# A local-attention convolution block on one core: probabilities stored and loaded earlier, and each engine's work of a unit put into groups

## Chip, cores, metric

One core of one Trainium2 chip runs the whole kernel. The metric is the device time of one execution in microseconds (us); the times quoted are medians of several runs.

## The reference, cut to what matters

The input x is (2, 256, 256, 256): image, row, column, channel. It is normalised over 32 groups of 8 channels, goes through an outlook-attention layer with window 3 and stride 2, and is added to the layer's output.

```python
xn = group_norm(x)                                # 32 groups of 8 channels
a  = mean_2x2(xn) @ attn_w.T + attn_b             # 128*128 windows, 8 heads * 9 * 9
a  = softmax(a * scale, axis=-1)                  # over the 9 taps q
v  = einsum('blpi,poi->blpo', unfold3x3(xn), Wp)  # each tap p has its own 256x256 weights
o  = einsum('bnlpq,bnlqd->bnlpd', a, v)           # 9x9 mixing in each window and head
y  = fold3x3(o) @ proj_w.T + proj_b               # overlapping windows are added up
out = x + y
```

All of it is float32. The products for v are made from split operands: x and the weights are each a high part plus a remainder (type fp32r), and three of the four products of parts are summed.

## The kernel before, in words

After a statistics pass over both images, the kernel walks over 256 units (128 for each image). A unit is one column of 128 windows. Its work is a pipeline over several units, written by hand as one `step(t)` for each engine; units in flight are told apart by ring slots (t mod 2 or mod 3), and semaphores count what is done. Most steps are the bodies of two hardware loops of 20 turns, 6 steps in each turn.

What is done for one unit, in the order of the data:

- `load_x` (L263, SyncE, SP): two DMAs of raw x. `less_mean` (L329, GpSimd, POOL) subtracts the mean (L334). `x_hi` (ScalarE, ACT, L550) makes the high part, `x_lo` (VectorE, DVE, L666) the remainder.
- `load_slab`, `sum_slab` (POOL, L340, L345, L347), `transpose_slab` (TensorE, PE, L486), `pool_out` (ACT, L580): the 2x2 mean, transposed.
- `logits` (PE, L450): 8 fp32 matmuls. `softmax_in` (DVE, L674 to L685): bias, maximum over the taps, subtraction. `exp` (ACT, L573). `softmax_out` (DVE, L691 to L701): sum, reciprocal, multiplication.
- `store_probs` (SP, L275): the probabilities to a scratch in HBM. `load_probs` (SP, L286): 14 DMAs that read them back with the nine taps on partitions, into one of two slots of `ag`.
- `v_group` 0 to 4 (PE, L424): the split products, 12 + 6 matmuls over 256 columns and 3 * 6 over 512, into one of two PSUM banks `psv` by turns. Group i waits until the group two places before it is out of its bank. `v_out` 0 to 4 (ACT, L561, L565, L567) scales them out of the bank into `vtok`.
- `move_v` (L231): ten DMAs that regroup v by taps into one of two slots of `vg`, five issued by SP and five by ACT.
- `combine` 0 to 3 (PE, L466): the mixing, fp32 matmuls with 32 weight columns each, 48, 48, 32 and 32 recorded instructions. `psc` has two banks, so piece s waits until `y_out(s - 2)` is done. `y_out` 0 to 3 (DVE, L716, L717) adds them up in `y3`.
- `project` 0 and 1 (PE, L477): 8 fp32 instructions each. Both write the same bank `psp`, so the second waits for `res_add` 0. `res_add` 0 and 1 (DVE, L725) add them to the residual; POOL loads the residual (L360), adds the bias to it (`bias_res`, L367) and stores it (L378).

Every engine and DMA queue runs its list strictly in the order of its `step`. In step t, PE combines unit t, projects t - 1, makes the products of t + 2, the logits of t + 3 and the transposes of t + 4. Before the change PE's order is combine 0, v 0, transposes, combine 1, project 0, v 1, combine 2, logits, combine 3, v 2, project 1, v 3, v 4; SP's is move_v(t + 1), load_probs(t + 1), store_probs(t + 2), load_x(t + 5). POOL's step is load_res(t), less_mean(t + 4), sum_slab(t + 5), load_slab(t + 6), a wait for both res_adds of t - 1, bias_res(t), store_res(t - 1).

The functions that the diff touches:

Of the kernel before, what the change touches and what calls it, by code (L numbers as in the profile page):

```python
# [62 lines left out]
def ring(t, n):  # L63
    return (t if isinstance(t, int) else t.c) % n
# [6 lines left out]
def present(t):  # L71
    return (not isinstance(t, int)) or 0 <= t < NT
# [27 lines left out]
def build(nc, x, conv_wt, attn_wt, attn_b, proj_wt, proj_b, avg_m, ident_m, out):  # L100
    with ExitStack() as ctx:
# [6 lines left out]
        def sem(name):  # L108
            return ctx.enter_context(nc.semaphore(name))
# [86 lines left out]
        s_c = sem("s_combined")  # L196
# [7 lines left out]
        def wait(eng, s, v):  # L204
            if isinstance(v, int) and v <= 0:
                return
            eng.wait_ge(s, v)
# [27 lines left out]
        @block.sync  # L235
        def _(sp):
            sp.dma_start(avgm, avg_m).then_inc(s_w, 16)
            sp.dma_start(wvt, conv_wt.rearrange("(a p) i j o -> p a i j o", p=P)).then_inc(s_w2, 16)

            def stat_tiles(i):  # L240
                for k in range(2):
                    if not (isinstance(i, int) and i == 0):
                        sp.wait_ge(s_bn, 2 * i - 1 + k)
                    n = i % (W // STAT_W)
                    src = x.rearrange("b (a h) w c -> (b a) h (w c)", a=2)[
                        bass.ds((i // (W // STAT_W)) * 2 + k, 1), :, bass.ds(n * STAT_W * C, STAT_W * C)]
                    sp.dma_start(xt[k], src.rearrange("o h f -> (o h) f").rearrange(
                        "h (w c) -> h w c", c=C)).then_inc(s_xt[k], 16)

            stat_tiles(0)  # L250
            sp.dma_start(wa[:], attn_wt.rearrange("(a p) f -> p a f", p=P)).then_inc(s_w, 16)
            sp.dma_start(wp[:], proj_wt.rearrange("(a p) o -> p a o", p=P)).then_inc(s_w, 16)
            sp.dma_start(ab[:], attn_b.partition_broadcast(P)).then_inc(s_w, 16)
            sp.dma_start(pb[:], proj_b.partition_broadcast(P)).then_inc(s_w, 16)
            sp.dma_start(ident[:], ident_m).then_inc(s_w, 16)
            with sp.Fori(1, B * STAT_TILES // 2) as i:
                stat_tiles(i)

            sp.wait_ge(s_st, STAT_DONE)
            sp.dma_start(sstat[:, 0:1], mean_c[0:1]).then_inc(s_std, 16)  # L260
            sp.dma_start(sstat[:, 1:2], rstd_c[0:1]).then_inc(s_std, 16)

            def load_x(t):  # L263
                k = ring(t, 2)
                wait(sp, s_lo, lin(t, 1, -1))
                for a in range(2):
                    src = x_rows[bass.ds(lin(t, 2), 2), a * P:(a + 1) * P, :].rearrange("h w c -> w h c")
                    sp.dma_start(xraw[:, k, a], src).then_inc(s_xl[k], 16)

            def store_probs(t):  # L270

                k = ring(t, 2)
                wait(sp, s_sm, lin(t, SM, SM))
                dst = bass.AP(scr.tensor, ring(t, 3) * SCR + NA, [[NA, P], [1, NA]])
                sp.dma_start(dst, tl[:, k]).then_inc(s_as, 16)  # L275

            def load_probs(t):

                k = ring(t, 2)
                wait(sp, s_as, lin(t, 16, 16))  # L280
                for n in range(GT + 1):
                    lo, hi = max(0, 2 * n - 2), min(GR, 2 * n + 1)
                    at = ring(t, 3) * SCR + n * NA + (lo - (2 * n - 2)) * PF
                    src = bass.AP(scr.tensor, at, [[NF, Q], [GT * NA, NG], [1, (hi - lo) * PF]])
                    dst = ag[Q * n:Q * (n + 1), k, :, lo:hi].rearrange("p g r f -> p g (r f)")
                    sp.dma_start(dst, src).then_inc(s_ag[k], 16)  # L286

            load_x(0)
            load_x(1)
            sp.wait_ge(s_std, 32)  # L290
            with nc.allow_non_contiguous_dma(reason="a few statistics"):
                for b in range(B):
                    for k in range(2):
                        sp.dma_start(cstat[:, b, k, :],
                                     sstat[b, k, 1:C + 1].rearrange("(a c) -> c a", a=2)).then_inc(s_stl, 16)
                    src = bass.AP(sstat.tensor, (2 * b + 1) * (C + 1), [[2, P], [1, 3]])
                    sp.dma_start(vscale[:, b], src).then_inc(s_stl, 16)
            sp.wait_ge(s_zero, ZEROED)
            for k in range(3):
                sp.dma_start(scr[k].rearrange("(p f) -> p f", p=P),  # L300
                             agvg[:, 2 * NG * C:2 * NG * C + SCR // P]).then_inc(s_scr, 16)
            sp.wait_ge(s_scr, 48)

            def step(t):
                if present(t + 1):
                    move_v(sp, t + 1, 0, NG // 2)
                if present(t + 1):
                    load_probs(t + 1)
                if present(t + 2):
                    store_probs(t + 2)  # L310
                if present(t + 5) and not (isinstance(t, int) and t + 5 < 2):
                    load_x(t + 5)

            run(sp, step)

        @block.gpsimd
# [91 lines left out]
        def _(pe):  # L408
# [21 lines left out]
            def v_group(t, i):  # L430
                bank = (ring(t, 2) + i) % 2
                if i == 0:
                    wait(pe, s_lo, lin(t, 1, 1))
                wait(pe, s_vev, lin(t, 9, EV[i - 2]) if i >= 2 else lin(t, 9, EV[3 + i] - 9))
                if i == 0:
                    product(t, bank, 0, 0, 0, 1)
                    last = product(t, bank, 1, 0, 1, 1)
                elif i == 1:
                    last = product(t, bank, 0, 0, 2, 1)
                else:  # L440
                    last = product(t, bank, 0, 1, i - 2, 2)
                last.then_inc(s_vmm, 1)
# [50 lines left out]
            def step(t):  # L493
                here, ahead = present(t), present(t + 2)
                if here:
                    combine(t, 0)
                if ahead:
                    v_group(t + 2, 0)
                if present(t + 4):
                    transpose_slab(t + 4)  # L500
                if here:
                    combine(t, 1)
                if present(t + -1):
                    project(t + -1, 0)
                if ahead:
                    v_group(t + 2, 1)
                if here:
                    combine(t, 2)
                if present(t + 3):
                    logits(t + 3)  # L510
                if here:
                    combine(t, 3)
                if ahead:
                    v_group(t + 2, 2)
                if present(t + -1):
                    project(t + -1, 1)
                if ahead:
                    v_group(t + 2, 3)
                    v_group(t + 2, 4)

# [18 lines left out]
        def _(act):  # L539
# [47 lines left out]
            def step(t):  # L587
                ahead = present(t + 2)
                if present(t + 3):
                    x_hi(t + 3)  # L590
                if present(t + 1):
                    move_v(act, t + 1, NG // 2, NG)
                if ahead:
                    v_out(t + 2, 0)
                if present(t + 4):
                    pool_out(t + 4)
                if ahead:
                    v_out(t + 2, 1)
                    v_out(t + 2, 2)
                if present(t + 3):  # L600
                    exp(t + 3)
                if ahead:
                    v_out(t + 2, 3)
                    v_out(t + 2, 4)

# [3 lines left out]
        def _(dve):  # L609
# [119 lines left out]
            def step(t):  # L729
                here, behind = present(t), present(t + -1)  # L730
                if here:
                    y_out(t, 0)
                if present(t + 3):
                    x_lo(t + 3)
                if here:
                    y_out(t, 1)
                if behind:
                    res_add(t + -1, 0)
                if here:
                    y_out(t, 2)  # L740
                if present(t + 3):
                    softmax_in(t + 3)
                if here:
                    y_out(t, 3)
                if behind:
                    res_add(t + -1, 1)
                if present(t + 3):
                    softmax_out(t + 3)
# [28 lines left out]
```

## Time and profile before

| What | Value |
|---|---|
| median of 3 runs | 5085.02 us (5069.92 to 5087.97) |
| the profiled execution's own time | 5096.31 us |
| span of the profiled execution | 5094.5 us |
| mean granted TensorE clock | 0.996 |
| PE busy | 4476.4 us (88% of the span) |
| DVE, POOL, ACT busy | 70%, 43%, 31% of the span |

In the page's slices PE is busy at 9 tenths or more from the fourth slice on; ahead of them lies the statistics pass. The DMA engines are busy at 7 to 8 tenths throughout the units. Busy shares are means over the whole span; the rows further down say which work lies behind which in one unit. In the trace L12 is line 12 of the kernel. PEld is the weight load of a matmul. An fp32 matmul is recorded as two instructions. A name with q, as SPq, is the sequencer that issues DMAs. A word behind "<-" in square brackets is what ended the idle time ahead of an instruction.

### The profile page before, as it was taken

The numbers are of one execution on the slowest core, as the hardware profiler recorded it, in microseconds if no ns is written. First come the engines' busy times: TensorE is split into PE (matmuls) and PEld (weight loads), VectorE is DVE, ScalarE is ACT, GpSimd is POOL, SyncE is SP. The second block draws the span as 40 slices with busy tenths as digits, with TensorE's granted clock in tenths as the row PEclk, the third lists the DMA queues.
The fourth block names the chain that finished last, engine by engine and source line by source line (L and its number), as shares of the span: only waits on it lengthen the run. The fifth ranks groups of instructions, "written<-read, shape, count | busy, mean of one in ns | idle before, by whom it ended". The sixth has DMA issues, their size and how long they took to land.

```text
span 5094.5 us, 150314 instructions
## 1 busy us (share of the span) xinstructions
PE 4476.4 (88%) x56848; PEld 3590.9 (70%) x56848; DVE 3567.5 (70%) x6996; ACT 1570.7 (31%) x3334; POOL 2187.8 (43%) x1807
## 2 busy tenths in 40 slices
PE   0003999999999999999999999999999999999998
PEld 0002777777777777777777777777777777777776
DVE  7887666666666766666766767667667666776774
ACT  0001333333333333333333333333333333333332
POOL 0002444444444444444444544444444444444443
PEclk9999999999999999999999999999999999999999
DMA  9784777787778877777778877778778777877785
GB/s 360 308 351 161 224 224 226 226 229 228 226 221 228 230 223 221 228 219 228 228 226 230 232 225 226 227 224 229 223 218 229 223 230 228 231 229 225 225 228 166
DMA packets 1000694, 1179.74 MB, mean 232 GB/s; under 512 B 416580, under 2 KB 863944, under 8 KB 995784
## 3 DMA queue, kind: packets, MB, share of 16 engines
q1 hardware_dynamic: 715400, 607.59, 39.8%
q0 software_dynamic: 110656, 402.70, 24.3%
q10 hardware_dynamic: 174080, 160.50, 13.8%
q8 instruction: 534, 8.75, 0.7%
q14 instruction: 24, 0.20, 0.0%
HBM read 627.02 MB, written 220.18 MB: 166 GB/s over the span
## 4 chain that ended last, share of the span: by engine, by line
PE 59%; SPq 21%; DMA 10%; issue 5%; DVE 4%; ACT 1%; DVEq 0%; POOL 0%; ACTq 0%
PE psv L424 23%; PE psc L466 15%; PE psp L477 12%; SPq L286 11%; SPq L231 10%; PE psl L450 8%; DMA agvg<-scr_probs 6%; DMA agvg<-in_x 4%; DVE res L616 2%; ACT vtok L567 1%; PE psx L486 1%; DVE slab L616 1%; DVE slab L623 1%; DVE agvg L652 0%; DVEq L616 0%
## 5 line engine op out<-in xcount | busy, mean ns | idle before, releaser
L466 PE MATMUL psc<-agvg 126*32 126x78 f32 x40960 | 1204.0, 251 | 122.9 <-DMA agvg<-scr_probs 83.9
L466 PEld LDWEIGHTS psc<-agvg 126*32 126x32 f32 x40960 | 962.3, 112 | 416.5 <-issue 375.4
L367 POOL TENSOR_TENSOR res<-res,pb 128x1024 f32<-128x1024 f32 (+1 forms) x256 | 640.4, 2502 | 1331.7 <-DVE res L725 1315.8
L424 PE MATMUL psv<-wvh,xl 128*128 128x256 f32 (+1 forms) x3072 | 1189.9, 387 | 7.9 <-ACT vtok L561 5.6
L424 PE MATMUL psv<-wvl,xh 128*128 128x256 f32 (+1 forms) x3072 | 1038.9, 338 | 18.1 <-issue 18.1
L424 PE MATMUL psv<-wvh,xh 128*128 128x256 f32 (+1 forms) x3072 | 1037.1, 338 | 0.0
L477 PE MATMUL psp<-wp,y 128*128 128x256 f32 x4096 | 996.7, 386 | 2.1 <-DVE res L725 2.1
L565 ACT ACTIVATE vtok<-psv,vscale 128x256 f32<-128x256 f32 x768 | 363.8, 474 | 1692.1 <-PE psv L424 1692.1
L477 PEld LDWEIGHTS psp<-wp,y 128*128 128x128 f32 x4096 | 757.9, 190 | 148.6 <-issue 45.0
L561 ACT ACTIVATE vtok<-psv,vscale 128x256 f32<-128x256 f32 x768 | 338.8, 475 | 1325.6 <-issue 1083.0
L424 PEld LDWEIGHTS psv<-wvh,xl 128*128 128x128 f32 x3072 | 579.5, 189 | 152.3 <-issue 87.2
L725 DVE TENSOR_TENSOR res<-psp,res 128x512 f32<-128x512 f32 (+1 forms) x512 | 353.7, 691 | 465.7 <-PE psp L477 463.1
L424 PEld LDWEIGHTS psv<-wvh,xh 128*128 128x128 f32 x3072 | 579.6, 189 | 89.2 <-issue 19.8
L360 POOL DMA_DIRECT2D res<-in_x x254 | 183.5, 723 | 1045.5 <-DMA out_y<-res 1015.3
L450 PE MATMUL psl<-wa,pooled 128*128 128x324 f32 x2048 | 628.0, 450 | 0.0
L424 PEld LDWEIGHTS psv<-wvl,xh 128*128 128x128 f32 x3072 | 581.1, 189 | 58.5
L693 DVE TENSOR_TENSOR quart<-half 128x144 f32<-128x144 f32 x256 | 601.6, 2350 | 8.8
L716 DVE TENSOR_TENSOR y<-psc,y 128x156 f32<-128x156 f32 x1016 | 294.8, 290 | 401.3 <-PE psc L466 393.8
L674 DVE TENSOR_TENSOR tl<-psl,ab 128x648 f32<-128x648 f32 x256 | 213.2, 833 | 475.5 <-PE psl L450 475.5
L334 POOL TENSOR_TENSOR xraw<-xraw,gmean 128x1024 f32<-128x1024 f32 x256 | 508.8, 1988 | 36.6 <-DMA xraw<-in_x 31.2
L450 PEld LDWEIGHTS psl<-wa,pooled 128*128 128x128 f32 x2048 | 369.1, 190 | 169.4 <-issue 42.9
L717 DVE COPY y<-psc 128x312 f32<-128x312 f32 (+1 forms) x1024 | 429.0, 419 | 10.0 <-PE psc L466 10.0
(70 smaller groups left out, 3973.8 us busy)
## 6 DMA issues: line engine op xcount, KB each, us to landing
agvg<-in_x SPq DMA_DIRECT2D x32, 4096.0 KB, 12.7
slab<-in_x POOLq DMA_DIRECT2D x256, 512.0 KB, 5.6
xraw<-in_x SPq DMA_DIRECT2D x512, 256.0 KB
res<-in_x POOLq DMA_DIRECT2D x254, 512.0 KB, 7.1
out_y<-res POOLq DMA_DIRECT2D x254, 512.0 KB
agvg<-vtok ACTq DMA_DIRECT2D x1024, 126.0 KB
agvg<-vtok SPq DMA_DIRECT2D x1024, 126.0 KB
scr_probs<-tl SPq DMA_DIRECT2D x256, 324.0 KB, 3.4
```

The costliest lines, as they stand in the source:

```text
L231: eng.dma_start(vg[at:at + Q * (hi - lo), k, g], src).then_inc(s_vg[k], 16)
L286: sp.dma_start(dst, src).then_inc(s_ag[k], 16)
L334: nc.gpsimd.tensor_tensor(cols, cols, mean, ALU.subtract).then_inc(s_xm, 1)
L367: nc.gpsimd.tensor_tensor(tile, tile, pb[:].unsqueeze(1).unsqueeze(1).broadcast_to([P, 2, n, C]), ALU.add).then_inc(s_rb, 1)
L424: last = nc.tensor.matmul(psv[:, bank, at * C:(at + n) * C], x_part[:, k, 2 * a + row, first:first + P], w_part[:, a, ki, kj].rearrange("p ...
L450: last = nc.tensor.matmul(psl[:, n, 0:NA // 2], pooled[:, k, a], wa[:, a, n * (NA // 2):(n + 1) * (NA // 2)], start=(a == 0), stop=(a == 1))
L466: last = nc.tensor.matmul(psc[part, s % 2, n // 4, 3 * GR * (g - g0):3 * GR * (g - g0 + 1)], vg[0:KP, k, g, n * HD:(n + 1) * HD], probs[:, n],
L477: last = nc.tensor.matmul(psp[:, n], y3[:, k, a, n, 1 + h * P:1 + (h + 1) * P], wp[:, a], start=(a == 0), stop=(a == 1))
L565: nc.scalar.activation(vtok[:, k, 3 * ki + 2], psv[:, bank, 0:C], ACT.Copy, scale=vscale[:, b, ki:ki + 1]).then_inc(s_vev, 1)
L693: nc.vector.tensor_tensor(quart[:], half[:, 0:2], half[:, 2:4], ALU.add).then_inc(s_sm, 1)
L717: nc.vector.tensor_copy(y3[:, k, :, 1:3, rows], y[:, :, 1:3]).then_inc(s_ye, 1)
L725: nc.vector.tensor_tensor(tile, psp[:, 2 - n:], tile, ALU.add).then_inc(s_ra, 1)
```

## The change

SP's step now begins with store_probs(t + 2), then comes move_v(t + 1), then load_x(t + 5), then load_probs(t + 2) (of the unit that was just stored; before it was load_probs(t + 1)). In the unrolled steps at the ends, load_probs waits for the combine that used the slot; inside the loops load_x's wait, for `x_lo`, stands ahead of it.

On PE the four combines are one group, then follow project 0, the transposes, the logits and project 1, which are all fp32, and then the five groups of split products. ACT takes exp ahead of all five v_outs; DVE takes the four y_outs ahead of x_lo. No instruction is added or removed inside the loops. The hunks below are load_probs and then the steps of SP, PE, ACT and DVE.

```diff
             def load_probs(t):
+                if isinstance(t, int):
+                    wait(sp, s_c, 4 * (t - 1))
                 wait(sp, s_as, lin(t, 16, 16))
...
             def step(t):
+                if present(t + 2):
+                    store_probs(t + 2)
                 if present(t + 1):
                     move_v(sp, t + 1, 0, NG // 2)
-                if present(t + 1):
-                    load_probs(t + 1)
-                if present(t + 2):
-                    store_probs(t + 2)
                 if present(t + 5) and not (isinstance(t, int) and t + 5 < 2):
                     load_x(t + 5)
+                if present(t + 2):
+                    load_probs(t + 2)
...
                 if here:
                     combine(t, 0)
-                if ahead:
-                    v_group(t + 2, 0)
+                    combine(t, 1)
+                    combine(t, 2)
+                    combine(t, 3)
+                if present(t + -1):
+                    project(t + -1, 0)
                 if present(t + 4):
                     transpose_slab(t + 4)
-                if here:
-                    combine(t, 1)
-                if present(t + -1):
-                    project(t + -1, 0)
-                if ahead:
-                    v_group(t + 2, 1)
-                if here:
-                    combine(t, 2)
                 if present(t + 3):
                     logits(t + 3)
-                if here:
-                    combine(t, 3)
-                if ahead:
-                    v_group(t + 2, 2)
                 if present(t + -1):
                     project(t + -1, 1)
                 if ahead:
+                    v_group(t + 2, 0)
+                    v_group(t + 2, 1)
+                    v_group(t + 2, 2)
                     v_group(t + 2, 3)
                     v_group(t + 2, 4)
...
-                if ahead:
-                    v_out(t + 2, 0)
                 if present(t + 4):
                     pool_out(t + 4)
-                if ahead:
-                    v_out(t + 2, 1)
-                    v_out(t + 2, 2)
                 if present(t + 3):
                     exp(t + 3)
                 if ahead:
+                    v_out(t + 2, 0)
+                    v_out(t + 2, 1)
+                    v_out(t + 2, 2)
                     v_out(t + 2, 3)
                     v_out(t + 2, 4)
...
                 if here:
                     y_out(t, 0)
+                    y_out(t, 1)
+                    y_out(t, 2)
+                    y_out(t, 3)
                 if present(t + 3):
                     x_lo(t + 3)
-                if here:
-                    y_out(t, 1)
                 if behind:
                     res_add(t + -1, 0)
-                if here:
-                    y_out(t, 2)
                 if present(t + 3):
                     softmax_in(t + 3)
-                if here:
-                    y_out(t, 3)
                 if behind:
                     res_add(t + -1, 1)
```

## Rows read from the trace of the kernel before

**Rows 1.** Groups by line, 1000 to 3000 us: line, engine, operation, shapes, count | busy, mean ns
```profile
L666 DVE TENSOR_TENSOR xl<-xraw,xh 128x1024 fp32r<-128x1024 f32 x111 | 135.1, 1217 | 0.0
```

**Rows 2.** Chain that ended last, one step: start us, length us, what
```profile
1998.87 3.93 DMA agvg<-scr_probs
...
2002.92 1.37 PE psc L466 x29
2004.29 1.62 PE psv L424 x12
2005.91 0.22 PE psx L486 x2
2006.13 1.31 PE psc L466 x29
2007.44 1.92 PE psp L477 x8
2009.37 0.72 PE psv L424 x6
2010.09 0.90 PE psc L466 x21
2010.98 2.38 PE psl L450 x8
...
2014.26 1.59 PE psv L424 x6
2015.85 1.73 PE psp L477 x8
2017.58 2.78 PE psv L424 x12
```

**Rows 3.** Waits, 1000 to 3000 us: engine line <- releaser: total us, times, longest us
```profile
PE psc L466 <- DMA agvg<-scr_probs: 32.5, 42, 1.8
...
PE psv L424 <- issue: 14.5, 15, 1.8
PE psc L466 <- issue: 12.1, 13, 1.7
```

**Rows 4.** Timeline of SP, the same step: start us, length us
```profile
2002.87 5.65 SPq L231 DMA_DIRECT2D agvg<-vtok  x5
2008.64 6.45 SPq L286 DMA_DIRECT2D agvg<-scr_probs  x14
2015.20 0.36 SPq L275 DMA_DIRECT2D scr_probs<-tl  x1
```

**Rows 5.** Timeline of DVE, the same step
```profile
2007.75 0.47 DVE L717 COPY y<-psc 128x312 f32<-128x312 f32 x1
2009.40 0.69 DVE L725 TENSOR_TENSOR res<-psp,res 128x512 f32<-128x512 f32 x1 [1.18 <-PE psp L477]
...
2013.49 0.83 DVE L674 TENSOR_TENSOR tl<-psl,ab 128x648 f32<-128x648 f32 x1 [1.89 <-PE psl L450]
...
2015.73 0.83 DVE L685 TENSOR_TENSOR tl<-tl,one 128x648 f32<-128x648 f32 x1
```

**Rows 6.** Timeline of ACT, the same step
```profile
2008.58 0.84 ACT L561 ACTIVATE vtok<-psv,vscale 128x256 f32<-128x256 f32 x2 [4.68 <-issue]
...
2016.69 0.74 ACT L573 ACTIVATE tl<-tl 128x648 f32<-128x648 f32 x1
```

**Rows 7.** Timeline of POOL, the same step
```profile
2000.00 2.52 POOL L367 TENSOR_TENSOR res<-res,pb 128x1024 f32<-128x1024 f32 x1 [5.43 <-DVE res L725]
...
2007.99 0.72 POOL L360 DMA_DIRECT2D res<-in_x  x1 [4.79 <-DMA out_y<-res]
...
2012.02 0.72 POOL L347 TENSOR_TENSOR slab<-slab 128x256 f32<-128x256 f32 x1
```

**Rows 8.** Timeline of POOL and DVE at the start of the units
```profile
454.93 1.98 POOL L334 TENSOR_TENSOR xraw<-xraw,gmean 128x1024 f32<-128x1024 f32 x1
455.98 2.02 DVE L666 TENSOR_TENSOR xl<-xraw,xh 128x1024 fp32r<-128x1024 f32 x1 [2.72 <-ACT xh L550]
```

## The prediction, made before the changed kernel had run

> **What bounds the kernel now.** I read the page first: PE is the busiest engine, and its units fill nine tenths of the span. A mean over the span does not say what sets the end, so I went to one step of the loop in the chain that ended last [rows 2]. The reader should see that from 2002.92 to 2020.36 us the chain is PE's list and nothing else: combine 0, v 0, transposes, combine 1, project 0, v 1, combine 2, logits, combine 3 (which the rows leave out and which is as long as combine 2), v 2, project 1, v 3 and v 4. That is 17.44 us. Ahead of it stands a transfer of probabilities of 3.93 us [rows 2]: in some steps PE is done first and waits for the two moves of SP, 5.65 us for five move_v DMAs and 6.45 us for fourteen loads [rows 4], plus the landing. So two chains of nearly one length run side by side.
>
> The mean step is 2000 / 111 = 18.0 us [rows 1]. The waits explain it [rows 3]: PE waits 32.5 us in 111 steps for probabilities, 0.29 a step, and 14.5 + 12.1 us, 0.24 a step, for "issue", in which no semaphore is late. 17.44 + 0.29 + 0.24 = 17.97.
>
> **The change part by part.**
>
> *Regrouping on PE: what goes.* The combine works with 32 weight columns, everything else with 128. The rows price a passage between the two. A combine of 48 takes 1.31 us and one of 32 takes 0.90, so an instruction costs 0.41 / 16 = 0.026 us and 160 cost 4.1; the four pieces as they stand take 1.37 + 1.31 + 0.90 + 0.90 = 4.48, so going in costs about 0.1 each time [rows 2]. Coming out: v 0 with 12 matmuls takes 1.62 us right behind a combine, while v 1 with 6 of the same takes 0.72 behind a projection, so 0.18 is lost; project 0 behind a combine takes 1.92, project 1 behind v takes 1.73, 0.19 lost; v 2 behind a combine takes 1.59, v 3 and v 4 together 2.78, 0.20 lost [rows 2]. The logits behind a combine should lose as much; I estimate 2.18 of the 2.38. A round trip is thus about 0.29 us, there are four in a step, and one stays: 3 * 0.29 = 0.87 us go, and PE's own work is 16.57 us. Bounds: 0.6 (coming out alone is saved) to 1.1 (the logits lose more). Between fp32 and split products the rows show no loss (project 0 to v 1, v 2 to project 1), so the new border at project 1 is priced at nothing, bounds -0.1 and 0.1.
>
> *Four combines in a row.* Combine 2 needs y_out 0, combine 3 needs y_out 1. y_out ends at 2008.22, which is 0.78 after its combine ended at 2007.44 [rows 2, 5]. From the step's start: combine 0 ends at 1.37, combine 1 at 2.60, combine 2 would end at 3.42. y_out 0 is done at 2.15, in time; y_out 1 at 3.38, and with some 0.1 for the way back (an estimate) combine 3 starts at 3.48 and ends at 4.44 (a held 48 took 1.37, sixteen fewer 0.41 less) instead of 4.24. Cost 0.2, bounds 0 and 0.4.
>
> *Split products last: a new wait.* This is the term that decides. All five v_outs on ACT now stand behind exp(t + 3), which needs softmax_in(t + 3), which needs the logits of this same step. PE makes v 0 and v 1 without them, since the two banks are free; v 2 needs bank 0 back, that is v_out 0. The chain from the step's start: combine 3 ends at 4.44, project 0 at 6.36, transposes at 6.58, logits at 8.76. softmax_in started 0.13 after the logits ended, and ran from 2013.49 to 2016.56, 3.07 us; exp started 0.13 later and takes 0.74; v_out 0 takes 0.84 [rows 2, 5, 6]. So 8.89, 11.96, 12.09, 12.83, 13.67, and v 2 may start at about 13.8. PE's cover in that time is project 1 (1.73), v 0 (1.44) and v 1 (0.72): it is through at 12.65. Counted in PE's own terms the unheld step would be 16.57 + 0.2 = 16.8; held, it is 13.8 plus three groups of 1.39 plus 0.1 into the combine, 18.0. The hold is about 1.2 us a step, bounds 0.8 and 1.6 (each of the four hand-overs may be 0.1 off). v 3 needs v_out 1, v 4 needs v_out 2; each has a group of 1.39 between, against 0.84 and a hand-over, so they are not held.
>
> *SP's queue.* Nothing is issued more: one store (0.36), five move_v (5.65), two x loads, fourteen probability loads (6.45) [rows 4]. The store moves ahead of move_v, whose own wait, for v_out 4, comes later than the softmax that the store waits for; behind the store only move_v is queued, and it has the whole step to land. load_x now stands behind move_v alone, waits for x_lo (near 6.3) and holds the fourteen loads behind it; these leave from about 8 to 15 and are needed one whole step after the step's end. So the 0.29 a step for probabilities goes; bounds 0.2 and 0.35. Each move is covered by nearly a step of slack and costs nothing itself.
>
> *DVE and POOL.* y_outs ahead of x_lo make x_lo later (5.1 to 6.3), which only load_x and the next step's v see. res_add 0 is done near 7.1, project 1 wants it at 8.76. softmax_out waits for exp, and ends near 18.1, against y_out 0 of the next step at 19.4: 1.3 us of slack. bias_res follows res_add 1, which now stands right behind softmax_in.
>
> A rule that speaks against this place of x_lo: at the start of the units x_lo took 2.02 us, when less_mean was running beside it (454.93 to 456.91), against 1.22 in the loop, where POOL is idle then [rows 1, 8]. It ended 1.09 after less_mean did, so it stood still until then. The Trainium skill (SBUF — State Buffer, section "SBUF: two separate sides") says that a VectorE operation with two SBUF inputs and a GpSimd operation that reads SBUF exclude each other for a whole instruction; this trace agrees. By that rule the new place costs what rival C below works out; by the loop's own rows it would cost nothing. I take nothing, as DVE has some 1.5 us ahead of softmax_in.
>
> *Sum.* 18.0 + 0.24 of "issue", which the change does not touch, is 18.24 us against 18.0: 0.22 * 256 = +56 us. The profiled execution took 5096 us, 11 more than the median of 5085; 5096 + 56 = 5152, and 5141 as a median. I say 5140. The bounds of the terms add to some 0.4 us a step either way (a longer front delays the logits as well, so a smaller saving and a larger hold add up): 5040 to 5245.
>
> **The rivals.**
>
> *A, the forecast:* the hold at v 2 takes the place of the passages and waits that go.
>
> *B, faster:* PE's cover reaches as far as the softmax chain. This decides if the chain from the end of the logits to v 2 is under 3.9 us instead of 5.0, or if ACT gets v_out 0 out early. Then the step is 16.8 + 0.24 = 17.0, 1.0 * 256 = 256 us less: 4830; a hold half as long gives about 4985. For it: before, no wait of PE for ACT is among these rows, and the passages are certain to go. Against it: the parts of the chain are single durations that hardly depend on the order.
>
> *C, slower still:* x_lo is shut out by POOL. From the start of bias_res to the end of sum_slab is 2000.00 to 2012.74, 12.74 us [rows 7]; started behind res_add 1 at 12.7, it ends 7.5 us into the next step. If x_lo must wait for that end, the round x_lo 1.22, res_add 0.69, softmax_in 3.07, res_add 0.69, POOL 12.74 is 18.4 us long and sets the step [rows 1, 5, 7]: 18.4 + 0.24, +0.64 * 256 = 164 us, 5250. It decides once DVE does not get in between POOL's operations. Against it: POOL's transfers may land faster in their new place, and sum_slab's two operations leave a gap. The page named above gives the exclusion; the length of the round is this trace's.
>
> *D, the passages stay:* if the loss belongs to every group's start rather than to the change of width, nothing of 0.87 is saved: 18.9 + 0.24, 5370. Against it, project 0 to v 1 shows no loss.
>
> **How the numbers follow.** A has 0.60, B 0.22, C 0.13, D 0.05. About 0.5%, 25 us, is what a measurement can tell from no change: 5060 to 5110. Of A, 0.37 lies above, 0.15 inside, 0.08 below; B is faster but for 0.02; C and D are slower. So faster 0.28, same 0.17, slower 0.55. The range 5020 to 5245 holds A, the near edge of B and part of C, and leaves out about 0.2. As signs are mixed: A's own range is 5040 to 5245.
>
> **What would show it.** In the profile after: no wait of combine for probabilities; combines as one stretch of 4.2 to 4.6 us; one wait for L561 (v_out 0) ahead of v 2 in every step, 0.8 to 1.6 us, which before did not occur; exp right behind softmax_in and v_out 0 right behind exp. I am wrong if that wait is missing or short (B), if x_lo takes 2 us or more in most steps and softmax_in starts late (C), or if a projection behind the transposes or v 0 behind project 1 is as slow as behind a combine (D).

## The result: slower by 6.2%, and the profile after

The changed kernel takes 5398.43 us (median of 4 runs, 5380.58 to 5407.99) against 5084.88, a ratio of 1.0619 with a 95% interval of 1.0583 to 1.0654. Forecast were 5140 us and a range of 5020 to 5245. The direction was right, the size was not: 313 us instead of 55.

The first lines of the profile page of the kernel after:

```profile
span 5399.1 us, 150328 instructions
## 1 busy us (share of the span) xinstructions
PE 4412.4 (82%) x56848; PEld 3661.0 (68%) x56848; DVE 3684.4 (68%) x6996; ACT 1601.6 (30%) x3334; POOL 2313.7 (43%) x1807
```

PE does the same 56848 matmuls and is busy 64 us less than before. It idles some 370 us more. Where, the chain that ended last shows, first in a step in the middle of a turn of the loop, then where a turn ends (start us, length us, what; to be read beside [rows 2]):

```profile
2005.72 2.60 PE psc L468 x67
...
2009.10 0.97 PE psc L468 x23
...
2010.38 1.93 PE psp L479 x8
2012.30 0.22 PE psx L488 x2
2012.52 2.18 PE psl L452 x8
2014.70 1.73 PE psp L479 x8
2016.43 2.13 PE psv L426 x18
...
2018.94 0.47 ACT vtok L557
...
2019.46 4.43 PE psv L426 x18
2023.89 2.59 PE psc L468 x61
...
2037.32 4.43 PE psv L426 x18
2041.76 4.39 issue
2046.15 1.84 PE psc L468 x40
2047.98 2.49 issue
2050.47 3.52 PE psc L468 x102
2053.99 1.92 PE psp L479 x8
```

The first step takes 2023.89 - 2005.72 = 18.17 us; the forecast had 18.0. Two projections at 1.93 and 1.73, logits at 2.18, one wait for ACT ahead of v 2: it is the forecast step. Then, where PE branches back to the top of its loop, two gaps named "issue" of 4.39 and 2.49 us stand ahead of and inside the combine. Counted in the trace from one start of combine 0 to the next, over all 40 turns, the first step of a turn takes 21.93 us on average, the sixth 21.39, the four between 18.0 (called the steady step below).

The waits, 1000 to 3000 us, which is 104 steps (engine line <- releaser: total us, times, longest us; to be read beside [rows 3]):

```profile
PE psc L468 <- issue: 113.2, 47, 5.2
PE psv L426 <- ACT vtok L557: 92.7, 104, 0.9
...
PE psp L479 <- DVE res L719: 1.4, 2, 1.3
```

The wait for probabilities is gone from the list. "issue" is 113.2 / 104 = 1.09 us a step, where it was 0.24. The wait for v_out 0 comes once in each of the 104 steps, 0.89 us.

The idle stretch has a second price. Busy times by stretch around the end of that turn (the columns after POOL are PE's granted clock, the DMA share and GB/s):

```profile
2036.00:2041.50 5.50, 4.61 (x22) 3.52 (x20) 5.12 (x7) 3.31 (x8) 3.05 (x2) 1.00 0.80 223
2041.50:2046.00 4.50, 0.26 (x2) 0.00 (x0) 0.03 (x1) 1.84 (x3) 2.91 (x3) 1.00 0.61 165
2046.00:2048.00 2.00, 1.84 (x56) 1.55 (x56) 0.02 (x1) 0.00 (x0) 1.74 (x2) 0.69 0.96 313
2048.00:2050.50 2.50, 0.03 (x4) 0.03 (x4) 0.69 (x2) 0.00 (x0) 0.00 (x0) 0.50 0.89 279
2050.50:2054.00 3.50, 3.50 (x105) 3.24 (x105) 1.26 (x4) 0.00 (x0) 0.00 (x0) 0.56 0.13 36
```

After 4.4 us without matmuls the granted clock falls to 0.50, which is the lower of its two levels (1.2 of 2.4 GHz), and most of the combine runs at it: 1.84 + 3.52 = 5.36 us on the chain. In the step above the whole group takes 4.66 us, its waits for y_out included, so beside the gaps this turn loses some 0.7 us more. The mean clock is 0.969 after and was 0.996.

### The profile page after: what moved, and what is told of

Its sections match the earlier page's. It is cut to its first block, busy times and chain, and to the rows that moved or that the text cites. A ratio compares the mean times of both kernels' runs of the same rounds, so it can differ in the third digit from the quotient of the medians.

```text
span 5399.1 us, 150328 instructions
## 1 busy us (share of the span) xinstructions
PE 4412.4 (82%) x56848; PEld 3661.0 (68%) x56848; DVE 3684.4 (68%) x6996; ACT 1601.6 (30%) x3334; POOL 2313.7 (43%) x1807
## 4 chain that ended last, share of the span: by engine, by line
PE 74%; issue 9%; DVE 9%; DMA 4%; ACT 3%; DVEq 0%; ACTq 0%; POOL 0%; SPq 0%; POOLq 0%
PE psv L426 29%; PE psc L468 19%; PE psp L479 15%; PE psl L452 10%; DMA agvg<-in_x 4%; ACT vtok L557 3%; DVE y L711 2%; DVE res L610 1%; DVE tl L679 1%; DVE tl L668 1%; PE psx L488 1%; DVE slab L610 1%; DVE half L671 1%; DVE slab L617 1%; DVE quart L673 0%
## 5 line engine op out<-in xcount | busy, mean ns | idle before, releaser
L468 PE MATMUL psc<-agvg 126*32 126x78 f32 x40960 | 1162.1, 261 | 274.4 <-issue 251.2
L468 PEld LDWEIGHTS psc<-agvg 126*32 126x32 f32 x40960 | 1021.6, 118 | 445.3 <-issue 368.8
L426 PE MATMUL psv<-wvh,xl 128*128 128x256 f32 (+1 forms) x3072 | 1114.5, 363 | 237.7 <-ACT vtok L557 237.7
L369 POOL TENSOR_TENSOR res<-res,pb 128x1024 f32<-128x1024 f32 (+1 forms) x256 | 606.0, 2367 | 1203.3 <-DVE res L719 1203.3
L685 DVE TENSOR_TENSOR half<-tl 128x288 f32<-128x288 f32 x256 | 655.2, 2559 | 57.9 <-ACT tl L569 57.9
L576 ACT ACTIVATE pooled<-psx,pbias,pscale 128x128 f32<-128x128 f32 x512 | 206.7, 454 | 1584.7 <-PE psx L488 1470.9
L452 PE MATMUL psl<-wa,pooled 128*128 128x324 f32 x2048 | 604.0, 438 | 0.0
L342 POOL DMA_DIRECT2D slab<-in_x x256 | 185.6, 725 | 900.5 <-PE psx L488 441.6
L561 ACT ACTIVATE vtok<-psv,vscale 128x256 f32<-128x256 f32 x768 | 365.0, 475 | 642.3 <-PE psv L426 642.3
L569 ACT ACTIVATE tl<-tl 128x648 f32<-128x648 f32 x256 | 190.9, 746 | 1095.7 <-DVE tl L679 1095.7
```

What stands on the lines that cost most here:

```text
L369: nc.gpsimd.tensor_tensor(tile, tile, pb[:].unsqueeze(1).unsqueeze(1).broadcast_to([P, 2, n, C]), ALU.add).then_inc(s_rb, 1)
L426: last = nc.tensor.matmul(psv[:, bank, at * C:(at + n) * C], x_part[:, k, 2 * a + row, first:first + P], w_part[:, a, ki, kj].rearrange("p ...
L452: last = nc.tensor.matmul(psl[:, n, 0:NA // 2], pooled[:, k, a], wa[:, a, n * (NA // 2):(n + 1) * (NA // 2)], start=(a == 0), stop=(a == 1))
L468: last = nc.tensor.matmul(psc[part, s % 2, n // 4, 3 * GR * (g - g0):3 * GR * (g - g0 + 1)], vg[0:KP, k, g, n * HD:(n + 1) * HD], probs[:, n],
L561: nc.scalar.activation(vtok[:, k, 3 * ki + 2], psv[:, bank, 0:C], ACT.Copy, scale=vscale[:, b, ki:ki + 1]).then_inc(s_vev, 1)
L569: nc.scalar.activation(tl[:, k], tl[:, k], ACT.Exp, scale=SCALE).then_inc(s_exp, 1)
```

## The experiments

Theory F: after a branch of its loop PE has no instructions for some microseconds; what still lies in its queue hides part of that, and the change took the cover away. In its first form, that of the first four runs, it blamed the short combine instructions behind the branch alone; the queue ahead of the branch came in with the runs after them. The rivals: H, the hold (PE's wait for v_out 0 ahead of v 2) costs more than forecast; S, SP's new queue is the loss; F2, a branch costs its stall wherever it stands, or, in the last runs, only what follows it matters. The diffs of this section are shortened: `..` stands for the calls between, and conditions are left out, as is a last `project` behind the loops where a cut needs it.

**The branch behind the combine.** PE's list is cut at another place of the same cycle:

```diff
 def step(t):
-    combine(t, 0) .. combine(t, 3)
     project(t - 1, 0)
...
     v_group(t + 2, 4)
+    combine(t + 1, 0) .. combine(t + 1, 3)
```

> The changed kernel with PE's loop cut at another place: combine(t + 1) ends step t instead of combine(t) beginning it, so PE runs the very same list in the same order, but the branch back now stands ahead of project 0 and no longer ahead of the combine. Theory F (PE runs out of its own instructions after each of the 40 branches, because 320 short ones come right behind the branch): the first and last step of a turn lose their 4.0 and 3.4 us over the steady 17.9, some 300 us in 40 turns; with 2 us a turn left as in the kernel before, 5399 falls to about 5170. Rival H (the hold ahead of v 2 or the softmax chain is the loss): the order of work is the same, so 5399 within 30. Rival S (SP's new queue is the loss): 5399 within 30.

5414.23 us (1.0656, 1.0631 to 1.0681): no gain, a miss of F's number. The trace says why; the chain at the end of a turn:

```profile
2047.93 1.02 PE psc L468 x19
...
2049.53 5.87 issue
2055.40 3.65 PE psp L479 x8
```

The second gap has all but gone (waits over 0.45 us between matmuls behind it are 0.5 to 0.6 us each), and the first has grown: 6.5 us in the median against 3.4, counted from the start of one matmul to the start of the next. The loss moved with the branch, which H and S do not allow, but it did not shrink.

**Fewer branches.** 12 or 30 steps in a turn instead of 6, for both kernels:

```diff
-BODY = 6
+BODY = 12
...
-    with eng.Fori(0, 20) as i:
+    with eng.Fori(0, 10) as i:
```

> The changed kernel with 12 steps in a turn instead of 6, so 20 turns instead of 40, nothing else. Theory F: the loss of about 7.5 us a turn is paid 20 times less often: 5399 - 150 = 5250. Rivals H and S: a step costs what it did, 5399 within 30.

> The kernel before with 12 steps in a turn instead of 6. Theory F: the 0.24 us a step that PE waits for nothing visible is paid half as often, -30 us: 5055. Rivals H and S: 5085 within 15.

> The changed kernel with 30 steps in a turn, so 8 turns. Theory F: the loss is in proportion to the turns; from 40 to 20 turns it was 191 us, 9.5 a turn, so 12 turns less give 5208 - 115 = 5095. Rival: if longer bodies have another use that is spent by now (or cost more of their own), 5208 within 30.

> The kernel before with 30 steps in a turn. Theory F: 0.6 us a turn by the run with 12, 32 turns less: 5060. Its steps would then still be 18 us, by the wait for probabilities; 5060 against some 5095 of the changed kernel with the same body would say that without branches the change is worth nothing, as the first sum had it.

| Turns | 40 | 20 | 8 |
|---|---|---|---|
| order of before | 5085 | 5068.43 | 5046.45 |
| changed order | 5398 | 5208.19 | 5134.76 |

The ratios to the kernel before are 0.9980 (0.9967 to 0.9993) and 0.9924 (0.9907 to 0.9941) for the old order with 20 and 8 turns, and 1.0249 (1.0221 to 1.0278) and 1.0099 (1.0080 to 1.0117) for the new one. A turn costs the new order 190 / 20 = 9.5 us and then 73 / 12 = 6.1, the old one 39 / 32 = 1.2. The price of a turn is not constant: the new order with 8 turns stayed 40 us above its number, and the old one gained 12 us from 20 turns (5068.43 against 5080.14, the kernel before measured beside it), less than half of the 30 expected. With 8 turns the orders are 88 us apart. Counted in the traces away from the ends of a turn, a step takes 17.96 us in the new order and 17.70 in the old one; 0.26 * 256 = 66 us belong to the steps, the rest to the branches that are left. The waits of the new order with 8 turns:

```profile
PE psc L468 <- issue: 16.8, 20, 2.9
```

16.8 us for 113.2 in the same 2000 us, and the granted clock is back at 0.994.

**SP's part alone left out.** The changed kernel with SP's old order:

```diff
 def step(t):
-    store_probs(t + 2); move_v(t + 1); load_x(t + 5); load_probs(t + 2)
+    move_v(t + 1); load_probs(t + 1); store_probs(t + 2); load_x(t + 5)
```

> The changed kernel with SP's step as it was before (move_v, load_probs of t + 1, store, x loads): the regrouping on PE, ACT and DVE alone. Theory F: PE's list is that of the changed kernel, so the stalls at the branch stay: 5400, at most 60 more if PE waits for probabilities again. Rival S: the loss goes with SP's order, 5100 or less. Rival H: 5400 as well, so this run does not tell F from H.

5467.07 us (1.0769, 1.0742 to 1.0796). The loss stays without SP's change, so S falls. SP's new order is worth 5467 - 5398 = 69 us here, near the 0.29 * 256 = 74 that the forecast gave it, but not for the forecast's reason: PE hardly waits for probabilities in this kernel either (1000 to 3000 us, 102 steps):

```profile
PE psc L468 <- issue: 138.2, 56, 6.3
...
PE psc L468 <- DMA agvg<-scr_probs: 1.3, 3, 0.6
```

The regrouping alone had removed that wait. What grew is the stall at the branch: the 38 branches that PE takes back to the top last 5.8 us on average instead of 4.9, 34 us in all, of 42 us between the two profiled executions. Why they last longer was not shown. The opposite, SP's change in the old PE order, was not tried: inside the loops the load would need a wait of its own.

**The branch inside the split products, and the hold.** The cut between v 1 and v 2; v_out 0 ahead of exp on ACT; and both.

```diff
 def step(t):
+    v_group(t + 1, 2) .. v_group(t + 1, 4)
     combine(t, 0) .. combine(t, 3)
...
     v_group(t + 2, 1)
-    v_group(t + 2, 2) .. v_group(t + 2, 4)
```

```diff
+    v_out(t + 2, 0)
     exp(t + 3)
-    v_out(t + 2, 0)
     v_out(t + 2, 1)
```

> The changed kernel with PE's loop cut between v 1 and v 2: the same list in the same order, the branch in the middle of the split products. Theory F, refined by the runs so far: new instructions come 4.5 to 7 us after a branch, and what PE's queue holds when the branch is taken hides part of it: 3.1 us in the kernel before, 1.3 in the changed one (the wait of v 4 holds the list back), 0.4 with the branch behind the combine. Here project 1, v 0 and v 1 are ahead of the branch with no late wait, 3.8 us, and the hold of 1.2 us ahead of v 2 hides more: 0.5 to 2.5 us left of 7.5 in a turn, 5399 falls to about 5160 (5120 to 5200). Rival F2 (each branch costs PE its 6 to 7 us wherever it stands): 5400 within 30, as with the branch behind the combine.

> The changed kernel with v_out 0 ahead of exp on ACT, nothing else. The hold ahead of v 2 should fall from 1.2 us to what the eviction of v 0 takes behind v 1, some 0.35: a steady step of 17.05 instead of 17.9, 218 us less. Theory F: the branch stands where it stood and v 4 still waits late, so the 7.5 us a turn stay: 5399 - 218 = 5180. If instead the stalls at the branch come from the hold alone: 4950 or less. If DVE or POOL sets the step: 5300 or more.

> Both edits together: the branch between v 1 and v 2, and v_out 0 ahead of exp. Theory F and the hold are separate costs and add: 5399 - 240 - 218 = 4940 (4900 to 5020, as there is less hold to hide the branch). Rival C of the prediction (a round through DVE and POOL of some 17.8 us): not under 5090.

The cut gave 5269.50 us (1.0369, 1.0338 to 1.0400): more than half of the way, 110 us short of the number, and not the 5400 of F2. With v_out 0 first it was 5208.92 (1.0252, 1.0232 to 1.0272), -190 us, so the hold is a cost of its own, and near the one forecast. Its waits:

```profile
PEld psv L426 <- ACT vtok L557: 45.8, 107, 0.4
PEld psp L479 <- DVE res L720: 33.2, 40, 1.5
```

The hold is down, and a new wait has come up: project 1 for res_add 0. Both together gave 5144.60 (1.0126, 1.0095 to 1.0157); from the changed kernel that is -254, less than the single edits' -129 and -190 together, as the expectation had it in sign: with the hold gone there is less to hide the branch (visible gap 4.2 us in the median against 3.6 with the cut alone). In size it is a miss, 5145 for 4940, and it did not yet exclude rival C of the prediction, which was put at 5090 or more.

To see why the cut fell short I counted in each trace, from the branch instruction of PE's list, the matmuls still to come from the queue, how long they last, and when the first one behind the branch starts (medians over the turns, us, each counted to the start of a matmul: "last for" to that of the last one left):

| Kernel | left in the queue | last for | first new one | visible gap |
|---|---|---|---|---|
| before (branch behind v 4) | 14 | 3.1 | 4.5 | 1.4 |
| changed (behind v 4) | 6 | 1.3 | 4.8 | 3.4 |
| behind the combine | 18 | 0.4 | 6.9 | 6.5 |
| between v 1 and v 2 | 17 | 1.9 | 5.5 | 3.6 |

So the queue holds 16 to 18 matmuls where no wait stands close ahead of the branch, not all 26 of project 1, v 0 and v 1 as that expectation had it; they last 0.4 us if they are the combine's. In the kernel before and in the changed one v 4 waits for v_out 2, and in both the branch is taken 0.16 us (median) after that has ended. Before, project 1 stands between v 2 and v 3, and 14 matmuls are still to run then; in the changed order v 2, v 3 and v 4 follow each other and only v 4's six are left. The hold has no part in this: with v_out 0 first it is six as well, and the visible gap is 3.7 us.

What the branch waits for can be read from the traces. PE's branch instruction is recorded itself; in the first loop of the kernel before and of the changed one (shortest/median/longest in ns):

```profile
L88 PEldq COMPARE_BRANCH  x20: 83/4076/4848, 630.0 to 2683.2; - x20
...
L88 PEldq COMPARE_BRANCH  x20: 76/5645/6079, 637.0 to 2851.6; - x20
```

The short one is the last of a loop, which does not go back to the top. The 38 that do take 3.4 to 5.4 us before and 4.1 to 6.1 after. In that time one or two transfers of 16 KB run on queue q8, whose kind the profile calls "instruction", and in the second gap another one does. At the end of the turn above, 2041.60 to 2044.00 and 2047.90 to 2050.50 us (packets, MB, share):

```profile
q8 instruction: 2, 0.03, 9.3%
...
q8 instruction: 1, 0.02, 2.9%
```

In the changed kernel the last of these transfers has landed 3.0 us after the branch started (median of 38), the branch ends 1.4 to 2.4 us after that landing, and its length goes with the landing (correlation 0.96). The second gap ends 1.3 to 1.7 us after a landing in all 38 turns (correlation of its length with the landing 0.99). The trace does not say for which engine a transfer is, but with this agreement I take both gaps as waits for PE's instructions. By this reading the cuts differ in two things: in how long the queue lasts, and in when the transfer lands, 2.7 us after the branch in the kernel before, 5.2 with the branch behind the combine, 4.0 between v 1 and v 2. Why it lands late in some places was not shown.

That leaves open whether the time in the queue is what counts, or only what follows; two more cuts tell them apart.

**Two cuts more.** The changed order cut between the logits and project 1, and the old order cut behind combine 3:

```diff
 def step(t):
+    project(t - 2, 1)
+    v_group(t + 1, 0) .. v_group(t + 1, 4)
     combine(t, 0) .. combine(t, 3)
...
     logits(t + 3)
-    project(t - 1, 1)
-    v_group(t + 2, 0) .. v_group(t + 2, 4)
```

```diff
 def step(t):
+    v_group(t + 1, 2); project(t - 2, 1); v_group(t + 1, 3); v_group(t + 1, 4)
     combine(t, 0)
...
     combine(t, 3)
-    v_group(t + 2, 2); project(t - 1, 1); v_group(t + 2, 3); v_group(t + 2, 4)
```

> The changed kernel with PE's loop cut between the logits and project 1, the same list in the same order. Theory F: when the branch is taken, PE's queue holds 14 to 18 matmuls wherever no wait holds the list back (14 in the kernel before, 18 behind the combine, 17 between v 1 and v 2), and 6 in the changed kernel. Here 16 matmuls are the logits, the transposes and most of project 0, about 3.7 us, and slow matmuls follow: of some 5 us to the first new instruction 1 to 2 us stay visible, a turn loses 2 to 3 us instead of 7.9, 5399 falls to 5180 (5130 to 5220). Rival F2 (only what follows the branch counts, and a cut ahead of slow matmuls gives what the cut between v 1 and v 2 gave): 5270.

> The kernel before, its list and order untouched, with PE's loop cut behind combine 3 instead of behind v 4. Theory F: the 16 to 18 matmuls in the queue are the combine's, 0.4 us instead of 3.1, so the first wait at each branch grows from 1.4 to some 6 us: 40 turns, +180 us, 5265 (5200 to 5330), a loss of the changed kernel's kind without its change. Rivals (the loss is bound to the new order): 5085 within 30.

The first took 5144.33 us (1.0128, 1.0110 to 1.0147): 254 us of the 313 are gone with the order of work untouched. Its chain at the branch:

```profile
2049.28 2.18 PE psl L452 x8
2051.46 1.65 issue
2053.11 1.99 PE psp L479 x8
```

The queue holds 17 matmuls that last 3.8 us, the first new one comes at 5.9, and 2.0 stay visible in the median; the granted clock is 0.994 again. The second took 5269.61 us (1.0376, 1.0355 to 1.0397): the kernel before, its list unchanged, loses some 190 us to a branch in the wrong place. Its chain there:

```profile
2089.39 3.48 issue
2092.87 2.92 PE psv L424 x6
2095.80 2.96 PE psp L477 x8
```

18 matmuls in the queue last 0.4 us, the visible gap is 4.7 us in the median, and the products behind it take 2.92 us instead of 1.59 [rows 2], the granted clock being 0.55 from 2092.8 to 2098.7. F2 falls with both, and so does the idea that the loss is bound to the new order.

**A version that beats both.** The cut between v 1 and v 2 with v_out 0 first and 30 steps in a turn; then also res_add 0 ahead of x_lo on DVE, with 30 and with 60 steps (4 turns):

```diff
 def step(t):
     y_out(t, 3)
-    x_lo(t + 3)
     res_add(t - 1, 0)
+    x_lo(t + 3)
     softmax_in(t + 3)
```

> As the run with both edits, and 30 steps in a turn, so 8 branches instead of 40. Theory F: 32 turns less at what is left of a turn's loss, 1 to 2.5 us: 30 to 80 us below the run with both edits. F2: the same. If what is left lies in the steady step: no change.

> The fastest kernel so far (branch between v 1 and v 2, v_out 0 ahead of exp, 30 steps in a turn) with res_add 0 ahead of x_lo on DVE. There x_lo takes 2.54 us on average beside POOL's operations against 1.22 alone, and project 1 waits for res_add 0 behind it in a good part of the steps, some 45 us in all. If that exclusion costs what the waits say: 4940. If x_lo, held later, makes softmax_in late instead: 4980 or more.

> The same with 60 steps in a turn, 4 turns. Theory F: 4 turns less at about 4 us: 15 us below the run with 30. If nothing is left at the branch: no difference beyond the noise.

Measured: 4982.52 (0.9815, 0.9795 to 0.9836), 4954.20 (0.9744, 0.9726 to 0.9762) and 4937.44 us (0.9710, 0.9692 to 0.9728). The first came 162 us below the same kernel with 40 turns, twice what its expectation allowed: 32 turns at 5 us. It also puts an end to rival C, whose round through DVE and POOL would have kept it above 5090. The reordering of DVE gave 28 of the 45 us hoped for. The last is 2.9% faster than the kernel before, and 109 us faster than the old order with 8 turns. In its trace the clock is 0.997.

## Why the prediction was wrong, point by point

**The step that failed** is the first line of the sum: "18.0 + 0.24 of 'issue', which the change does not touch". The change does touch it. Those 0.24 us a step, 1.4 a turn, were the visible rest of a stall at each branch of the loop and of a smaller one behind it; 3.1 us of the stall lay behind the products that PE still had in its queue. The regrouping changed both sides of the branch: ahead of it v 2, v 3 and v 4 now follow each other, so that 6 matmuls are left to hide behind instead of 14, and behind it stand 160 short combine instructions instead of 48 and then split products, and a second gap of 2.6 us (median) opens there. A turn loses 3.9 + 3.4 = 7.3 us over its steady step of 18.0, or 292 us in 40 turns, with the lowered clock in it, against 46 in the old order (1.1 a turn, counted the same way); the difference of 246 is most of the 313. The rows that would have told it were among those I read: the "issue" waits have a longest of 1.8 us [rows 3], too long and too few (15 and 13 in 111 steps) for something that every step pays. I spread them over the steps as if they were a rate and did not ask where in the loop they stand. The Trainium skill (Runtime: NRT & Kernel Launch, section "Instruction fetch mechanics") says that a taken branch out of the pages at hand breaks the sequential prefetch and stalls the engine until the target's page has come. The traces agree: the first new matmul comes 4.5 to 6.9 us after the branch, and 16 KB transfers of kind "instruction" land in that time, 1.4 to 2.4 us before the branch of the changed kernel ends.

**The rest of the sum** is borne out by the steady steps and by the kernels with 8 turns, but for SP's term. Parts of DVE's timeline in one step after (start us, length us), to be read beside [rows 5, 8]:

```profile
2010.88 2.20 DVE L660 TENSOR_TENSOR xl<-xraw,xh 128x1024 fp32r<-128x1024 f32 x1
...
2014.83 0.83 DVE L668 TENSOR_TENSOR tl<-psl,ab 128x648 f32<-128x648 f32 x1 [1.15 <-PE psl L452]
...
2017.06 0.83 DVE L679 TENSOR_TENSOR tl<-tl,one 128x648 f32<-128x648 f32 x1
```

softmax_in runs from 2014.83 to 2017.89, 3.06 us against 3.07 before.

- Passages: project 0 keeps 1.93 us, project 1 1.73, the logits take the 2.18 that were estimated, and v 0 with v 1 take 2.13 (forecast 2.16): right. Rival D is out.
- Combines in a row: the group takes 4.66 us from its start to project 0's, forecast 4.44. Right in kind, 0.2 short.
- The hold: v 2 starts 2019.46 - 2005.72 = 13.7 us into the step; forecast 13.8. The wait itself is 0.89 us where the sum had about 1.2, as the longer combines bring PE to v 2 later. The steady step is 18.0 on average, as forecast. Removing the hold alone gave 190 of the 218 us that were expected of it. This was the term that I called decisive; it is right, and it was not what decided.
- SP: the wait for probabilities is gone, as forecast. That the run without SP's change is 69 us slower, near the 74 of the sum, is luck: the wait is not back there (1.3 us in 102 steps), and its branches are longer. The fourteen loads take longer to issue in their new place, 8.70 us for 6.45, and still have their slack (SP's timeline, beside [rows 4]):

```profile
2014.80 8.70 SPq L288 DMA_DIRECT2D agvg<-scr_probs  x14
```

- Rival C, x_lo shut out by POOL: the exclusion is there. Its group by line, 1000 to 3000 us (beside [rows 1]), and POOL's timeline around the instance shown above (beside [rows 7]):

```profile
L660 DVE TENSOR_TENSOR xl<-xraw,xh 128x1024 fp32r<-128x1024 f32 x104 | 154.3, 1483 | 0.0
```

```profile
2010.71 1.27 POOL L347 TENSOR_TENSOR slab<-slab 128x512 f32<-128x512 f32 x1
2012.06 1.60 POOL L349 TENSOR_TENSOR slab<-slab 128x256 f32<-128x256 f32 x1
```

x_lo started at 2010.88 and took 2.20 us; by these times it stood until the first of them ended and then held up the second, which takes 0.72 when alone [rows 7]. On average it costs x_lo 0.27 us (1.48 against 1.22), and PE waited for res_add 0 twice in 104 steps: no cost in this kernel, as forecast. Once the hold was gone such waits came up (40 above), and in the last version 28 us went with them. The Trainium skill's rule that the prediction weighed (SBUF — State Buffer, section "SBUF: two separate sides") agrees with the trace in the exclusion.

With 8 turns, where branches count little, the orders are 88 us apart, 66 of it in the steps (17.96 against 17.70 us); the sum had 56. So the prediction of the step was right and the prediction of the loop around it was missing. The chance of 0.55 for "slower" was for the wrong reason too: most of the loss is in no case of mine.

## What to carry to other kernels

A loop has a place where it is cut, and that place is part of an engine's schedule: put the branch behind work that is long for each instruction and has no late wait, and ahead of work that is long for each instruction. Before pricing a new order of instructions, find out where "issue" waits stand, once a step or once a turn, and what hides the rest of them. If the stalls cannot be hidden, a longer body pays for itself: both orders gained from it here, the new one 264 us.

## What the runs showed of the hardware that was not expected

- From a branch of PE's loop to the first matmul behind it: 4.5 to 6.9 us in the medians of six kernels with 40 turns, visible only as far as the 6 to 18 matmuls still in the queue do not last. With the combine's short instructions behind the branch a second gap of 2.6 us (median) follows in the changed kernel.
- A taken branch of PE lasts until a transfer of kind "instruction" has landed: in the changed kernel it ends 1.4 to 2.4 us after that in all 38 cases, and a branch that is not taken lasts 0.08 us. The long gaps behind a branch that the profile names "issue" go with such transfers.
- In the old order cut behind the combine PE's granted clock fell from 1.00 to 0.50 around a gap of 3.5 us without matmuls (0.55 on average in the 5.9 us afterwards); where 2.0 us stayed visible, in the changed order cut ahead of project 1, the mean clock was 0.994. Gap and clock together make a stall dearer than its length: by 0.7 us in the turn shown.
- Going into the combine, with its 32 weight columns, and out of it costs about 0.29 us by the rows, an estimate that the passages of the changed kernel bear out, while a change between fp32 and split products costs nothing that the rows show.
